# Final stage of a vision-transformer kernel: first normalisation on ACT, exponential read from PSUM, squared norms from the variance

## Chip, cores and metric

One core of one Trainium2 chip. The metric is the device time of the whole kernel in microseconds (us), as the median of the runs.

## The reference, cut to what matters

64 images of 197 tokens with 128 values each go through a patch embedding and four transformer layers. What follows is computed by three stages of the kernel; the change is in the first of them:

```python
h = layernorm(h, norm_w, norm_b)                   # first normalisation of the stage
x = (h - mean) / sqrt(var + 1e-5)                  # second normalisation, no weights
dist2 = max(sq[:, None] + sq[None, :] - 2 * x @ x.T, 0)    # sq = sum(x * x)
attn = softmax(exp(-dist2), axis=-1)
h = h + attn @ x
g = (h - mean) / sqrt(var + 1e-5)                  # third normalisation
out = h + moe(g)                                   # router and 8 experts
```

## The kernel before, in words

A patch stage and four layers fill the first 2588 us. The stage named r_ (for its tiles) follows, then a mixture-of-experts stage. In the r_ stage the 64 images are taken as 32 pairs. A pair is four tiles of 99 partitions by 128 values (98 tokens and the class token, twice per image), held in the resident tile h.

The stage is a software pipeline written out by hand: `slots` (L1301 on) calls each engine's `body(k, j, on)` for k = -8 to 32. `LAGS` says which pair each piece of work takes in slot k: `norm_stats` pair k+8, `norm` k+7, `unit_stats` k+6, `unit` k+5, `turn` k+4, `kernel` k+3, `mix` k+2, `final_stats` k+1, `final` k, `route` k-1. Slots -8 to 0 are written out (the fill), slots 1 to 20 are a loop of five rounds with four slots each, and slots 21 to 32 are written out again (the drain). Engines are tied only by semaphores; each engine runs its pieces in the order of its own body.

Order within a slot:

- POOL (L1345 on): `r_xc` = h - mean (L1362) and `r_g` = xc * rstd (L1367), the third normalisation; `r_yw` = yn * weight (L1373) and h = yw + bias (L1376), the end of the first; `r_nsq` = -sum of squares / 2 (L1381); `r_var` = variance + eps (L1387) and `r_rstd` = var to the power -0.5 (L1391), 12 columns for all three normalisations at once, used in the next slot.
- ACT (L1395 on): copy of the transposed g (`r_gT`, L1400); `r_kern` = exp(2 * dist) (L1406), one instruction of 396 columns per image; copy and square of the transposed u (`r_uT`, L1411 and L1412), called turn below; `r_prob` = exp(kern) (L1418); four squares of u with an accumulator (L1425).
- PE (L1430 on): transposes of g (L1439), 16 instructions that make dots = u u^T - column norms/2 (L1451, L1452), router logits (L1458), transposes of u (L1465), attention times u (L1474).
- DVE (L1480 on): 12 `bn_stats` (L1495); four `r_dist` = min(dots + nsq, 0) out of PSUM (L1505); the first normalisation `r_yn` and the second `r_u` as four `tensor_scalar` each (L1522); 12 `bn_aggr` into `r_mv` (L1536); a copy of the logits (L1541); for each image a reciprocal (L1547) and two additions into h (L1551), called mix below.

The wait that feeds the normalisations, before:

```python
                    if applies:
                        dve.wait_ge(rstd_ready, slot - 1)
```

It stands after the statistics and the distances in DVE's body.

Of the kernel before, what the change touches and what calls it, by code (L numbers as in the profile page):

```python
# [9 lines left out]
def build(nc, A, out):  # L10
# [5 lines left out]
    ALU = mybir.AluOpType  # L16
# [22 lines left out]
    with top:  # L39
# [1207 lines left out]
        with ExitStack() as st:  # L1247
# [18 lines left out]
            square = sb("r_square", [R, 4, D])  # L1266
            sqsum = sb("r_sqsum", [R, NU, 4])
            nsq = sb("r_nsq", [R, NU, 4])
            uT = sb("r_uT", [128, 2, W2])
            uT2 = sb("r_uT2", [128, 2, W2])  # L1270
            dist = sb("r_dist", [R, 2, 2, W])
            kern = sb("r_kern", [R, 2, 2 * W])
# [8 lines left out]
            mv_ready, var_ready, rstd_ready, applied = (sem("r_" + n) for n in ("mv_ready", "var_ready", "rstd_ready", "applied"))  # L1281

            consts, rows_in, st_ready, yn_ready, weighted, normed, u_ready, sq_ready, nsq_ready = (sem("r_" + n) for n in (
                "consts", "rows_in", "st_ready", "yn_ready", "weighted", "normed", "u_ready", "sq_ready", "nsq_ready"))
            uT_ps, uT_ready, uT2_ready, dots_ps, dist_ready, kern_ready, prob_ready, attn_ps, rden_ready, h_done = (sem("r_" + n) for n in (
                "uT_ps", "uT_ready", "uT2_ready", "dots_ps", "dist_ready", "kern_ready", "prob_ready", "attn_ps", "rden_ready", "h_done"))
# [58 lines left out]
            def _(pool):  # L1345
# [11 lines left out]
                def body(k, j, on):  # L1357
# [19 lines left out]
                    if "unit" in on:  # L1377
                        n = k + 5
                        pool.wait_ge(sq_ready, n + 1)
                        wait(pool, dist_ready, n * 2 - 6)  # L1380
                        pool.tensor_tensor(nsq[:, (j + 1) % 4, :], sqsum[:, (j + 1) % 4, :], mhalf[:, 0, :], ALU.mult).then_inc(nsq_ready, 1)  # L1381
                    if {"norm_stats", "unit_stats", "final_stats"} & on:
# [5 lines left out]
                        wait(pool, applied, n - 2)  # L1388
# [6 lines left out]
            def _(act):  # L1395
                def body(k, j, on):
# [4 lines left out]
                    if "kernel" in on:  # L1401
                        for im in range(2):
                            n = k * 2 + (6 + im)
                            act.wait_ge(dist_ready, n + 1)
                            wait(act, prob_ready, n - 1)
                            act.activation(kern[:, im, :], dist[:, im, :, :].rearrange("p t c -> p (t c)"), ACT.Exp, scale=2.0).then_inc(kern_ready, 1)  # L1406
                    if "turn" in on:
# [4 lines left out]
                        act.activation(uT2[:, j % 2, :], ps[:, 0, 0:W2], ACT.Square).then_inc(uT2_ready, 1)  # L1412
                    if "kernel" in on:
                        for im in range(2):
                            n = k * 2 + (6 + im)
                            act.wait_ge(kern_ready, n + 1)
                            wait(act, attn_ps, n - 3)
                            act.activation(prob[:, (j + 1) % 2, im, :], kern[:, im, :], ACT.Exp).then_inc(prob_ready, 1)  # L1418
# [11 lines left out]
            def _(pe):  # L1430
# [3 lines left out]
                def body(k, j, on):  # L1434
# [6 lines left out]
                    if "kernel" in on:  # L1441
# [4 lines left out]
                        for im in range(2):  # L1446
                            wait(pe, dist_ready, n * 2 + (im - 1))
# [671 lines left out]
```

## Time and profile before

| what | us |
|---|---|
| median of 3 runs | 3340.94 |
| the 3 runs | 3315.21, 3340.94, 3346.45 |
| the profiled execution | 3325.19 |
| its span in the profile | 3323.5 |

The span runs from the first to the last instruction; the profiled execution's own time is 1.7 us longer. DVE is the vector engine, ACT the scalar (activation) engine, POOL GpSimd, PE the matrix engine and PEld its weight loads. A row of the timeline merges neighbouring instructions of one kind: its length runs from the first start to the last end, and instructions overlap slightly, so that the next row can start before this one ends. L numbers are lines of the kernel before.

### The profile page before, as it was taken

How to read it: one execution, taken by the hardware profiler on the slowest of the kernel's cores; microseconds unless marked ns; L12 is line 12 of the kernel's file. 1: busy time of each engine (PE TensorE's matmuls, PEld its weight loads, DVE VectorE, ACT ScalarE, POOL GpSimd, SP SyncE). 2: the span in 40 equal slices, each digit the busy share in tenths (PEclk: the TensorE clock that was granted, in tenths of full speed). 3: DMA queues.
4: the chain of work that ended last, by engine and by line, in shares of the span. 5: the costliest groups of instructions: out<-in, count | busy, mean ns of one | idle time of the engine just before them, and what ended most of it. 6: DMA issues, size and time to landing. Idle time of an engine off the chain costs nothing. (4 is left out here: it accounts for less than half of the span.)

```text
span 3323.5 us, 87623 instructions
## 1 busy us (share of the span) xinstructions
PE 2925.8 (88%) x27838; PEld 2147.3 (65%) x27838; DVE 2332.7 (70%) x6246; ACT 1924.3 (58%) x3586; POOL 1596.2 (48%) x1854
## 2 busy tenths in 40 slices
PE   8789999899999999999999999999999577772785
PEld 8656666586666667766666686666668466661453
DVE  7657777786777777777777687777768788877110
ACT  6457777665777766577777566777756233330221
POOL 0245555254555523555554264555413566662577
PEclk9879999998999998999999799999979777785897
DMA  9443333202333320233333023333300011111233
GB/s 333 153 84 83 85 84 90 54 14 59 86 83 89 85 67 6 48 89 83 85 84 90 9 38 76 84 86 89 85 21 1 7 35 35 35 50 5 56 61 39
DMA packets 210663, 228.06 MB, mean 69 GB/s; under 512 B 53920, under 2 KB 196094, under 8 KB 210430
## 3 DMA queue, kind: packets, MB, share of 16 engines
q1 hardware_dynamic: 198840, 216.40, 26.5%
q0 software_dynamic: 11264, 8.66, 2.0%
q8 instruction: 115, 1.88, 0.3%
q14 instruction: 118, 0.97, 0.1%
q10 hardware_dynamic: 326, 0.15, 0.0%
HBM read 50.18 MB, written 17.51 MB: 20 GB/s over the span
## 5 line engine op out<-in xcount | busy, mean ns | idle before, releaser
L1035 DVE TENSOR_REDUCE negmax<-ps 99x4 f32<-99x792 f32 x1024 | 1004.9, 981 | 257.3 <-PE ps L738 251.7
L579 ACT ACTIVATE probs<-ps 99x792 f32<-99x792 f32 x1024 | 847.1, 827 | 334.4 <-PE ps L725 305.4
L725 PE MATMUL ps<-Q,K 49*99 49x198 f32 x4096 | 449.7, 299 | 65.1 <-ACT probs L579 60.5
L782 PE MATMUL ps<-probs,V 99*32 99x198 f32 (+1 forms) x8192 | 468.9, 348 | 0.4 <-ACT probs L579 0.4
L725 PEld LDWEIGHTS ps<-Q,K 49*99 49x99 f32 x4096 | 263.9, 165 | 230.6 <-ACT probs L579 107.1
L738 PE MATMUL ps<-K,Q 48*99 48x198 f32 x4096 | 376.8, 263 | 10.5 <-DVE negmax L1035 7.3
L478 POOL CAST hi<-xqk 128x396 fp32r<-128x396 f32 x256 | 132.7, 518 | 499.5 <-ACT xqk L558 490.0
L738 PEld LDWEIGHTS ps<-K,Q 48*99 48x99 f32 x4096 | 271.3, 166 | 25.1 <-DVE negmax L1035 14.3
L782 PEld LDWEIGHTS ps<-probs,V 99*32 99x32 f32 (+1 forms) x8192 | 219.9, 112 | 100.7 <-issue 4.4
L480 POOL TENSOR_TENSOR lo<-xqk,hi 128x396 fp32r<-128x396 f32 x256 | 268.4, 1048 | 20.5
L906 PEld LDWEIGHTS ps<-wfc,hid 128*99 128x99 f32 x2048 | 236.4, 166 | 33.5 <-issue 17.7
L761 PE MATMUL ps<-yT,wqkv 128*128 128x396 f32 x512 | 245.4, 562 | 3.9 <-ACT xqk L558 2.0
L906 PE MATMUL ps<-wfc,hid 128*99 128x128 f32 x2048 | 246.1, 274 | 0.0
L503 POOL TENSOR_TENSOR var<-mv,eps_t 99x4 f32<-99x4 f32 x128 | 25.9, 202 | 364.9 <-DVE mv L1110 364.9
L892 PE MATMUL ps<-zT,wfc 128*128 128x396 f32 x512 | 200.7, 516 | 0.3 <-DVE bfc L1152 0.3
L646 ACT ACTIVATE hid<-ps,bfc 128x396 f32<-128x396 f32 x256 | 137.1, 586 | 106.4 <-PE ps L892 106.3
L1052 DVE TENSOR_TENSOR h<-ps,h 99x256 f32 (+1 forms) x256 | 108.6, 424 | 114.4 <-PE ps L811 113.9
L794 PE MATMUL ps<-ident,oU 128*99 128x128 f32 x1024 | 181.2, 301 | 0.0
L558 ACT ACTIVATE xqk<-ps,bqkv 128x396 f32<-128x396 f32 x256 | 150.5, 588 | 51.0 <-PE ps L761 50.2
L794 PEld LDWEIGHTS ps<-ident,oU 128*99 128x99 f32 x1024 | 125.4, 172 | 83.1 <-issue 82.9
L458 POOL TENSOR_TENSOR rstd<-mv,eps_t 99x4 f32<-99x4 f32 x128 | 25.5, 199 | 318.1 <-DVE mv L1027 318.1
L811 PE MATMUL ps<-wproj,oT 128*99 128x128 f32 x1024 | 160.3, 280 | 11.7 <-ACT oT L572 7.1
(246 smaller groups left out, 5788.0 us busy)
## 6 DMA issues: line engine op xcount, KB each, us to landing
Q<-hi SPq DMA_DIRECT2D x512, 99.0 KB, 3.3
K<-hi SPq DMA_DIRECT2D x512, 99.0 KB, 3.5
xt<-in_x SPq DMA_DIRECT2D x16, 2352.0 KB, 9.5
Q<-lo SPq DMA_DIRECT2D x256, 99.0 KB, 3.5
K<-lo SPq DMA_DIRECT2D x256, 99.0 KB, 3.5
out_dram<-h SPq DMA_DIRECT2D x64, 98.0 KB
table<-r_g SPq DMA_DIRECT2D x64, 98.0 KB
Q<-mT SPq DMA_DIRECT2D x256, 6.2 KB
```

What stands on the lines that cost most here:

```text
L480: pool.tensor_tensor(lo[:, i, :], xqk[:, i, :], hi[:, i, :].bitcast(f32), ALU.subtract).then_inc(parts_ready, 1)
L558: act.activation(xqk[:, i, :], ps[:, 5, 0:W2], ACT.Identity, bias=bqkv[:, i:i + 1]).then_inc(x_ready, 1)
L579: act.activation(probs[:, 2 * g:2 * g + 2, :], ps[0:R, 0:2, 0:2 * W], ACT.Exp, scale=SCALE).then_inc(probs_ready, 1)
L725: last = pe.matmul(ps[0:R, o, t * W:(t + 1) * W], K[rows, b, c, im * W + t * R:im * W + (t + 1) * R], Q[rows, b, c, im * W:(im + 1) * W], ...
L738: last = pe.matmul(ps[0:R, 2 + o, t * W:(t + 1) * W], Q[rows, b, c, im * W + t * R:im * W + (t + 1) * R], K[rows, b, c, im * W:(im + 1) * ...
L761: pe.matmul(ps[:, 5, 0:W2], wqkv[:, i * D:(i + 1) * D], yT[:, :], start=True, stop=True).then_inc(qk_ps, 1)
L782: last = pe.matmul(ps[32 * i:32 * i + 32, 4, c * W:(c + 1) * W], V[0:rows_k, b, im * 2 + tk, hd, :], probs[0:rows_k, im * HEADS + hd, tk * ...
L794: last = pe.transpose(ps[0:R, 6, (2 * t + c) * 128:(2 * t + c + 1) * 128], oU[:, c * W + t * R:c * W + (t + 1) * R], ident[:, :])
L811: last = pe.matmul(ps[0:R, 6, t * D:(t + 1) * D], oT[:, t * R:(t + 1) * R], wproj[:, :], start=True, stop=True)
L892: last = pe.matmul(ps[:, c, 0:W2], wfc1[:, c * D:(c + 1) * D], zT[:, p % 2, :], start=True, stop=True)
L906: last = pe.matmul(ps[0:R, 4 + 2 * (p % 2), t * D:(t + 1) * D], hid[:, p % 2, c, t * R:(t + 1) * R], wfc2[:, c, :], start=(c == 0), stop=( ...
L1035: dve.tensor_reduce(negmax[:, im, :, :, c].rearrange("p t o -> p o t"), ps[0:R, 2:4, 0:2 * W].rearrange("p o (t c) -> p o t c", t=2), AX.X ...
```

## The change

Four edits, all in this stage.

1. The first normalisation moves from DVE to ACT: four `Identity` activations with scale = rstd and bias = shift. DVE makes shift = -mean * rstd for both normalisations (99x8) at the head of its slot. The second normalisation stays on DVE.
2. The sum of squares is worked out from the variance: DVE makes `half_sq` = -128 * var * rstd and `neg_sq` = half_sq * rstd (99x4 each). ACT's four squares and POOL's `r_nsq` go.
3. ACT takes the exponential straight from PSUM, four instructions of 198 columns with scale 2 and bias `neg_sq`; `r_dist` and its four DVE instructions go.
4. DVE clamps the result at 1 in place, one `tensor_scalar` of 396 columns per image, between ACT's two exponentials.

DVE's wait for `rstd_ready` now stands at the head of its body.

```diff
@@ gpsimd body
-                    if "unit" in on:
-                        n = k + 5
-                        pool.wait_ge(sq_ready, n + 1)
-                        wait(pool, dist_ready, n * 2 - 6)
-                        pool.tensor_tensor(nsq[:, (j + 1) % 4, :], sqsum[:, (j + 1) % 4, :], mhalf[:, 0, :], ALU.mult).then_inc(nsq_ready, 1)
...
-                        wait(pool, applied, n - 2)
+
+                        wait(pool, yn_ready, k + 7 if type(k) is not int else min(k + 7, PAIRS))
+                        wait(pool, u_ready, k + 5 if type(k) is not int else min(k + 5, PAIRS))
+                        wait(pool, sq_ready, k + 5 if type(k) is not int else min(k + 5, PAIRS))
@@ scalar body
                     if "kernel" in on:
+
                         for im in range(2):
                             n = k * 2 + (6 + im)
-                            act.wait_ge(dist_ready, n + 1)
+                            act.wait_ge(dots_ps, n + 1)
+                            act.wait_ge(sq_ready, k + 4)
                             wait(act, prob_ready, n - 1)
-                            act.activation(kern[:, im, :], dist[:, im, :, :].rearrange("p t c -> p (t c)"), ACT.Exp, scale=2.0).then_inc(kern_ready, 1)
+                            for t in range(2):
+                                last = act.activation(kern[:, im, t, :], ps[0:R, 2 + im, t * W:(t + 1) * W], ACT.Exp, scale=2.0,
+                                                      bias=neg_sq[:, (j + 3) % 4, 2 * im + t:2 * im + t + 1])
+                            last.then_inc(kern_ready, 1)
...
+                    if "norm" in on:
+                        n = k + 7
+                        act.wait_ge(shift_ready, k - FIRST)
+                        wait(act, weighted, n - 1)
+                        act.sem_inc(passed, 1)
+                        for t in range(4):
+                            last = act.activation(yn[:, (j + 1) % 2, t, :], h[:, bass.ds(n * 4 + t, 1), :].rearrange("p a d -> p (a d)"), ACT.Identity,
+                                                  scale=rstd[:, (j + 1) % 2, 0, t:t + 1], bias=shift[:, (j + 1) % 2, 0, t:t + 1])
+                        last.then_inc(yn_ready, 1)
                     if "kernel" in on:
                         for im in range(2):
                             n = k * 2 + (6 + im)
-                            act.wait_ge(kern_ready, n + 1)
+                            act.wait_ge(clamped, n + 1)
...
-                    if "unit" in on:
-                        n = k + 5
-                        act.wait_ge(u_ready, n + 1)
-                        wait(act, nsq_ready, n - 3)
-                        wait(act, sq_ready, n)
-                        for t in range(4):
-                            last = act.activation(square[:, t, :], u[:, (j + 1) % 4, t, 0:D], ACT.Square, accum_out=sqsum[:, (j + 1) % 4, t:t + 1])
-                        last.then_inc(sq_ready, 1)
@@ tensor body
-                            wait(pe, dist_ready, n * 2 + (im - 1))
+                            wait(pe, kern_ready, n * 2 + (im - 1))
@@ vector body
                     slot = k - FIRST + 1
                     lns = [(name, i) for name, i in LNS if name + "_stats" in on]
+                    applies = [name for name, i in LNS[:2] if name in on]
+                    if applies:
+                        dve.wait_ge(rstd_ready, slot - 1)
+
+                        if type(k) is not int or k > FIRST + 2:
+                            wait(dve, yn_ready, k + 6 if type(k) is not int else min(k + 6, PAIRS))
+                            wait(dve, u_ready, k + 4 if type(k) is not int else min(k + 4, PAIRS))
+                        dve.scalar_tensor_tensor(shift[:, (j + 1) % 2, :, :], mv[:, (j + 1) % 2, 0:2, :, 0], -1.0, rstd[:, (j + 1) % 2, 0:2, :],
+                                                 ALU.mult, ALU.mult).then_inc(shift_ready, 1)
+                    if "unit" in on:
+
+                        n = k + 5
+                        wait(dve, sq_ready, n)
+                        dve.scalar_tensor_tensor(half_sq[:, :], mv[:, (j + 1) % 2, 1, :, 1], -float(D), rstd[:, (j + 1) % 2, 1, :],
+                                                 ALU.mult, ALU.mult).then_inc(half_ready, 1)
+                        dve.wait_ge(half_ready, n + 1)
+                        wait(dve, kern_ready, n * 2 - 6)
+                        dve.tensor_tensor(neg_sq[:, (j + 1) % 4, :], half_sq[:, :], rstd[:, (j + 1) % 2, 1, :], ALU.mult).then_inc(sq_ready, 1)
...
                     if "kernel" in on:
-                        n = k + 3
-                        dve.wait_ge(nsq_ready, n + 1)
                         for im in range(2):
-                            dve.wait_ge(dots_ps, n * 2 + (im + 1))
-                            wait(dve, kern_ready, n * 2 + (im - 1))
-                            for t in range(2):
-
-                                last = dve.tensor_scalar(dist[:, im, t, :], ps[0:R, 2 + im, t * W:(t + 1) * W],
-                                                         nsq[:, (j + 3) % 4, 2 * im + t:2 * im + t + 1], 0.0, ALU.add, ALU.min)
-                            last.then_inc(dist_ready, 1)
+                            n = k * 2 + (6 + im)
+                            dve.wait_ge(kern_ready, n + 1)
+                            dve.tensor_scalar(kern[:, im, :, :], kern[:, im, :, :], 1.0, None, ALU.min).then_inc(clamped, 1)
+                    if "unit" in on:
+                        n = k + 5
+                        wait(dve, attn_ps, n * 2 - 6)
                         for t in range(4):
-                            last = dve.tensor_scalar(dst[:, t, :], h[:, bass.ds(n * 4 + t, 1), :].rearrange("p a d -> p (a d)"),
-                                                     mv[:, (j + 1) % 2, i, t, 0:1], rstd[:, (j + 1) % 2, i, t:t + 1], ALU.subtract, ALU.mult)
-                        last.then_inc(done, 1)
...
+                            last = dve.tensor_scalar(u[:, (j + 1) % 4, t, 0:D], h[:, bass.ds(n * 4 + t, 1), :].rearrange("p a d -> p (a d)"),
+                                                     mv[:, (j + 1) % 2, 1, t, 0:1], rstd[:, (j + 1) % 2, 1, t:t + 1], ALU.subtract, ALU.mult)
+                        last.then_inc(u_ready, 1)
```

## Rows read from the trace of the kernel before

**Rows 1.** Windows, the stage: length; PE, PEld, DVE, ACT, POOL busy; PEclk; DMA.

```profile
2588.00:2983.00 395.00, 269.31 (x1536) 235.71 (x1536) 328.69 (x1378) 140.93 (x481) 254.00 (x245) 0.77 0.13 34
```

**Rows 2.** Timeline, POOL, one slot; start, length, operation, [idle before].

```profile
2789.11 2.28 POOL L1391 TENSOR_TENSOR r_rstd<-r_var,r_mhalf 99x12 f32<-99x12 f32 x1 [0.17 <-POOL r_var L1387]
2791.65 1.04 POOL L1362 TENSOR_TENSOR r_xc<-h,r_mv 99x512 f32<-99x512 f32 x1 [0.26 <-issue]
2792.77 1.04 POOL L1367 TENSOR_TENSOR r_g<-r_xc,r_rstd 99x512 f32<-99x512 f32 x1
2795.44 1.32 POOL L1373 TENSOR_TENSOR r_yw<-r_yn,r_wnorm 99x512 f32<-99x512 f32 x1 [1.63 <-DVE r_yn L1522]
2797.03 1.28 POOL L1376 TENSOR_TENSOR h<-r_yw,r_bnorm 99x512 f32 x1 [0.27 <-POOL r_yw L1373]
2799.96 0.20 POOL L1381 TENSOR_TENSOR r_nsq<-r_sqsum,r_mhalf 99x4 f32<-99x4 f32 x1 [1.64 <-ACT r_square L1425]
2800.11 0.21 POOL L1387 TENSOR_TENSOR r_var<-r_mv,r_eps_t 99x12 f32<-99x12 f32 x1
2800.49 2.28 POOL L1391 TENSOR_TENSOR r_rstd<-r_var,r_mhalf 99x12 f32<-99x12 f32 x1 [0.17 <-POOL r_var L1387]
...
2814.20 2.28 POOL L1391 TENSOR_TENSOR r_rstd<-r_var,r_mhalf 99x12 f32<-99x12 f32 x1 [0.17 <-POOL r_var L1387]
```

**Rows 3.** Timeline, DVE, the same slot and the start of the next.

```profile
2790.55 2.42 DVE L1495 BATCH_NORM_STATS2 r_stats<-h 99x6 f32 x12 [0.36 <-DVE h L1551]
2792.88 1.40 DVE L1505 TENSOR_SCALAR r_dist<-r_ps,r_nsq 99x198 f32<-99x198 f32 x4
2794.20 1.10 DVE L1522 TENSOR_SCALAR r_yn<-h,r_mv,r_rstd 99x128 f32 x4
2795.22 3.18 DVE L1522 TENSOR_SCALAR r_u<-h,r_mv,r_rstd 99x128 f32 x4
2798.83 0.90 DVE L1536 BATCH_NORM_AGGREGATE r_mv<-r_stats 99x2 f32<-99x6 f32 x12 [0.43 <-DVEq L1528]
...
2804.18 1.07 DVE L1495 BATCH_NORM_STATS2 r_stats<-h 99x6 f32 x5 [2.93 <-issue]
```

**Rows 4.** Timeline, ACT's turn copy and PE, the same slot.

```profile
2795.21 0.49 ACT L1412 ACTIVATE r_uT<-r_ps 128x396 f32<-128x396 f32 x1
...
2795.84 0.98 PE L1451 MATMUL r_ps<-r_uT 128*99 128x198 f32 x2 [1.26 <-ACT r_uT L1412]
...
2801.75 0.54 PE L1465 MATMUL r_ps<-ident,r_u 99*128 99x99 f32 x4
```

**Rows 5.** Timeline, layer stage: a four-element DVE operation meets a POOL cast.

```profile
768.53 0.52 POOL L478 CAST hi<-xqk 128x396 fp32r<-128x396 f32 x1
768.60 0.47 DVE L1116 SCALAR_TENSOR_TENSOR shift<-mv,rstd 99x4 f32<-99x4 f32 x1
```

**Rows 6.** Nearest prices: timeline of L629; lines L572 and L1820 (min/median/max).

```profile
2574.57 0.87 ACT L629 ACTIVATE z<-h,shift,rstd 99x128 f32<-99x128 f32 x2
...
L572 ACT ACTIVATE oT<-ps x256: 329/336/338, 216.7 to 2477.1; 128x198 f32<-128x198 f32 x128
...
L1820 DVE TENSOR_SCALAR pT<-expd,rsum x1: 631/631/631, 2990.0 to 2990.0; 128x792 f32<-128x792 f32 x1
```

**Rows 7.** Timeline, POOL's power operations: fill, ends of the loop, drain.

```profile
2605.20 2.28 POOL L1391 TENSOR_TENSOR r_rstd<-r_var,r_mhalf 99x12 f32<-99x12 f32 x1
...
2613.51 2.28 POOL L1391 TENSOR_TENSOR r_rstd<-r_var,r_mhalf 99x12 f32<-99x12 f32 x1
...
2659.98 2.28 POOL L1391 TENSOR_TENSOR r_rstd<-r_var,r_mhalf 99x12 f32<-99x12 f32 x1
...
2896.06 2.28 POOL L1391 TENSOR_TENSOR r_rstd<-r_var,r_mhalf 99x12 f32<-99x12 f32 x1 [0.17 <-POOL r_var L1387]
...
2939.38 2.28 POOL L1391 TENSOR_TENSOR r_rstd<-r_var,r_mhalf 99x12 f32<-99x12 f32 x1 [0.17 <-POOL r_var L1387]
...
2947.15 2.27 POOL L1391 TENSOR_TENSOR r_rstd<-r_var,r_mhalf 99x12 f32<-99x12 f32 x1 [0.17 <-POOL r_var L1387]
```

More of the change, by code:

```diff
@@ L1265, in build @@
             u = sb("r_u", [R, NU, 4, UW])
-            square = sb("r_square", [R, 4, D])
-            sqsum = sb("r_sqsum", [R, NU, 4])
-            nsq = sb("r_nsq", [R, NU, 4])
+            shift = sb("r_shift", [R, 2, 2, 4])
+            half_sq = sb("r_half_sq", [R, 4])
+            neg_sq = sb("r_neg_sq", [R, NU, 4])
             uT = sb("r_uT", [128, 2, W2])
             uT2 = sb("r_uT2", [128, 2, W2])
-            dist = sb("r_dist", [R, 2, 2, W])
-            kern = sb("r_kern", [R, 2, 2 * W])
+            kern = sb("r_kern", [R, 2, 2, W])
             prob = sb("r_prob", [R, 2, 2, 2 * W])
@@ L1415, in body @@
                             n = k * 2 + (6 + im)
[L1416 removed]
+                            act.wait_ge(clamped, n + 1)
                             wait(act, attn_ps, n - 3)
[L1418 to L1426 removed]
+                            act.activation(prob[:, (j + 1) % 2, im, :], kern[:, im, :, :].rearrange("p t c -> p (t c)"), ACT.Exp).then_inc(prob_ready, 1)
                 slots(act, body)
@@ L1508, in body @@
-                    applies = [(name, i) for name, i in LNS[:2] if name in on]
-                    if applies:
-                        dve.wait_ge(rstd_ready, slot - 1)
-                    for name, i in applies:
-                        n = k + LAGS[name]
-                        if name == "norm":
-                            wait(dve, weighted, n - 1)
-                            dst, done = yn[:, (j + 1) % 2, :, :], yn_ready
-                        else:
-                            wait(dve, attn_ps, n * 2 - 6)
-                            wait(dve, sq_ready, n - 3)
-                            dst, done = u[:, (j + 1) % 4, :, 0:D], u_ready
-                        for t in range(4):
-                            last = dve.tensor_scalar(dst[:, t, :], h[:, bass.ds(n * 4 + t, 1), :].rearrange("p a d -> p (a d)"),
-                                                     mv[:, (j + 1) % 2, i, t, 0:1], rstd[:, (j + 1) % 2, i, t:t + 1], ALU.subtract, ALU.mult)
-                        last.then_inc(done, 1)
@@ L1525, in body @@
-                    if applies:
-                        dve.wait_ge(done, k + LAGS[applies[-1][0]] + 1)
-                    if type(k) is not int or k > FIRST:
-                        dve.sem_inc(applied, 1)
+                            n = k * 2 + (6 + im)
[4 more added lines that the diff above has]
+                        wait(dve, attn_ps, n * 2 - 6)
+                        for t in range(4):
+                            last = dve.tensor_scalar(u[:, (j + 1) % 4, t, 0:D], h[:, bass.ds(n * 4 + t, 1), :].rearrange("p a d -> p (a d)"),
+                                                     mv[:, (j + 1) % 2, 1, t, 0:1], rstd[:, (j + 1) % 2, 1, t:t + 1], ALU.subtract, ALU.mult)
+                        last.then_inc(u_ready, 1)
@@ L1529, in body @@
                     if lns:
                         dve.wait_ge(st_ready, slot)
-                        wait(dve, applied, slot - 2)
+                        wait(dve, shift_ready, min(slot - 1, PAIRS + 2) if type(slot) is int else slot - 1)
+                        wait(dve, sq_ready, min(k + 6, PAIRS) if type(k) is int else k + 6)
+                        wait(dve, u_ready, min(k + 6, PAIRS) if type(k) is int else k + 6)
                         wait(dve, centred, k)
```

10 lines of the change are left out of this document (5 added, 5 removed).

## The prediction

> **What bounds the kernel now.** I read the windows view first, then POOL's timeline, DVE's, and those of ACT and PE. The stage takes 395 us, 12% of the span. DVE is busy 329 of them, POOL 254, PE 269, ACT 141 [rows 1]. Only this stage is edited, so 1% of the kernel (33 us, about what a measurement of this kernel can tell from no change) is 8% of the stage.
>
> A slot is best counted from the end of POOL's power operation, which I call P. In the slot shown P is 2789.11 + 2.28 = 2791.39, and the next is 2802.77: 11.4 us. Over the 20 slots of the loop P goes from 2662.26 to 2898.34, 236.1 us or 11.8 per slot [rows 2, 7]; the mean is higher because every fourth slot, which closes the loop, takes 13.7 (2802.77 to 2816.48) [rows 2]. DVE is the bound: it starts the statistics at 2790.55, before P, and has its next operation waiting nearly throughout; the gaps are 0.36 and 0.43 us [rows 3]. Nobody waits for rstd: the normalisation that needs it starts at 2794.20, 2.8 us after P. In the loop-closing slot DVE alone stands still 2.93 us before the statistics [rows 3].
>
> One thing in DVE's rows is not work. Four yn take 1.10 us and four u 3.18, though both are the same operation on the same sizes [rows 3]. POOL's yw (2795.44 to 2796.76) and h (2797.03 to 2798.31) lie on the u [rows 2]. So two of four u sit out a POOL operation, 2.1 us per slot. A tiny DVE operation does so too: a four-element one that began 0.07 us after a POOL cast of 0.52 took 0.47 and ended with it [rows 5]. The distances, which read PSUM, lay on r_g without loss (1.40 us for four) [rows 2, 3].
>
> **The change part by part.** *DVE loses* the distances (2792.88 to 2794.20, 1.32 us) and yn (to 2795.22, 1.02) [rows 3]. *It gains* two clamps of 396 columns. No such row exists; 792 columns from SBUF took 0.631 and 128 take about 0.33 (1.10 for four that follow each other by 0.255) [rows 3, 6], so 0.45 us each by the line between them, 0.8 for both with overlap. Bounds: 0.33 (a 128-column one) and 0.63 each. It gains three small operations (shift, half_sq, neg_sq), 0.15 to 0.2 us each with their waits when nothing is in the way; the nearest row is the hindered one, 0.47 [rows 5], and if it meets xc or g it waits up to 1.04 [rows 2]. I take the collision, for the reason below. Counted as work alone DVE saves 1.0 us per slot.
>
> *But the wait for rstd moves ahead of everything.* Before, statistics, distances and yn ran while the power operation finished. Now a loop closes every slot: P, small operations, statistics, clamps, u, aggregation, var and power, next P. What lies behind aggregation on DVE (logits and mix, about 1.7 us: 2799.73 to 2801.25) is hidden behind POOL's 2.7 us from 2800.11 to 2802.77 [rows 2, 3], with nearly 1 us of DVE idle. A gain counts only if this loop gets shorter.
>
> The loop walked through, times from P:
> - POOL runs xc 0.26 to 1.30 and g 1.38 to 2.42, as now [rows 2].
> - DVE wakes, passes two more waits (each piece of the kind costs about 0.1: 0.43 for four before the aggregation [rows 3]), and runs shift about 0.2 to 0.35, just ahead of xc. half_sq comes after another wait, meets xc and ends at 1.4; neg_sq waits for it, meets g and ends at 2.5.
> - Statistics 2.7 to 5.1 (2.42 us [rows 3]).
> - ACT runs the four Identity from 0.35: two took 0.87 at 0.49 each [rows 6], so four take 1.64, end 2.0. That is before g ends, so yw runs 2.45 to 3.76 and h 4.03 to 5.3 [rows 2]. Both lie on statistics and harm nothing; the first clamp meets the end of h.
> - Clamps to 5.9, four u (now free of POOL) to 6.95, the gap of 0.43, aggregation to 8.25 [rows 3], var and power 2.7 [rows 2]: next P at 10.95.
>
> So a plain slot goes from 11.35 to 10.95. Of the 2.3 us taken off and the 2.1 of collisions avoided, most come back as 2.2 of small operations held up, 0.8 of clamps, and the end of the power operation that DVE now waits for. In the loop-closing slot DVE comes back 2.93 us after its mix [rows 3], about P + 2.0 instead of P + 0.2; shift meets the end of g (2.5), yn ends at 4.15, yw and h run 4.2 to 7.05 and fall on the clamps and the first u; the same sum gives 12.5 (before 13.7). Mean (3 x 10.95 + 12.5)/4 = 11.3 against 11.8: 20 slots save 9 us.
>
> *Fill.* There is no xc and g, but also less to hide behind. Slots -7 and -6 are POOL's chain alone: P + 1.95 (yn by ACT in place of DVE), 2.7 for yw and h, 2.7 for var and power, 7.35 where DVE's yn gave about 6.5: +1.6 for both. Slots -5 to -2 took 8.31 (2607.48 to 2615.79) [rows 7]; statistics of two kinds end at 2.3, u and clamps run into yw and h (1.95 to 4.7), and the walk gives 8.9, 8.9, 9.6, 9.6: +3.8. Slot -1 gains 0.9. Together +4.5. *Drain.* Slots 21 to 24 stay within 0.3. Slot 25 took 7.76 (2941.66 to 2949.42) [rows 7] because DVE did not wait for P; now neg_sq ends 2.5, eight statistics 4.3, clamps 5.0, u 6.0, aggregation 7.0, P 9.7: +1.9, and slot 26 the same. From slot 27 nothing waits at the head and POOL's own sequence (xc, g, var, power, 5.0) sets the time in both. Together +3.8.
>
> *Costs that I put at nothing.* ACT loses squares and gains 1.64 of Identity; four exponentials of 198 columns out of PSUM stand near 0.336 each [rows 6], 1.3 against about 1.1; ACT is busy 36% [rows 1] and the cover holds as long as its turn ends before P. PE's chain to it: g ends P + 2.42, transposes 0.5, dots and logits 5.9 (2795.84 to 2801.75, with the granted clock at its lower level of 1.2 GHz for much of it: mean 0.77 in the stage), transposes 0.54, turn 0.9 [rows 1, 4]: P + 10.4 against 11.3 when shift is there. With that 0.9 us of cover gone, yn would start late and push h into the clamps. POOL's nsq (0.20 [rows 2]) goes from behind the wait, inside the sum. Waits added to POOL ahead of the power are for things done a slot earlier. Exp and Identity ask for no table load: L629 shows Identity between gelu's and no load.
>
> Sum: -9 + 4.5 + 3.8 = about -1 us. The profiled 3325.2 becomes 3324; applied to the median, 3340.9 becomes 3340. (The profiled execution lies 16 us under the median and within the three runs shown.)
>
> **A rule against the change.** The four-element row was held for the length of the POOL operation [rows 5]; distances out of PSUM were not held [rows 2, 3]. The Trainium skill ("SBUF — State Buffer", section "Who interferes with whom") states it as an exclusive lock between GpSimd and any VectorE instruction in a two-port mode or with two SBUF inputs. By that rule this change replaces four operations that cannot collide by two clamps and three small ones that all can. The trace agrees for the row named; the walk with no lock at all is the third rival.
>
> **Rivals.**
> - *Shift itself falls behind xc* (decides: whether it starts later than P + 0.26). Then shift ends 1.33, yn 3.0, yw and h run 3.05 to 5.9, half_sq goes behind g, the clamps wait for h: P at 11.5, mean with the closing slots 11.75. The loop saves 1, drain's slots 21 to 24 cost 2 more: 3350, slower than before. For it: the margin is 0.05 us and in the loop waits are on registers. Against: in the fill yn started 0.03 us after the power operation.
> - *All three small operations slip in before xc.* Statistics 0.7 to 3.1, clamps collide with yw, u with h (until 5.65), aggregation to 7.8, P at 10.5, mean 11.0: -16 in the loop, -1 in the drain, +4.5: 3328.
> - *No collisions for these operations at all.* P at about 9.1 (DVE's 0.75 + 2.35 + 0.8 + 1.05 + 1.3 + 2.7), where POOL's 8.1 and PE's 9 us per slot are near too. Mean 9.6, -44 in the loop and -7 in the drain: 3290. Against: rows 2, 3 and 5.
> - *The change doesn't do what it says:* an Identity or Exp that reloads ACT's tables each slot. It would add some us per slot and 1% or more; no row speaks for it.
>
> **How the numbers follow.** Forecast (same within 1%, 3340) 0.5; shift behind xc (3350) 0.2; small ones slip in (3328) 0.15; no collisions (3290) 0.08; anything that adds over 1 us per slot 0.07. The runs before spread 31 us, so each case carries some 12 us either way. Range 3304 to 3368. Faster by over 1% comes from the no-collision case and a part of the third: 0.13; slower by over 1%: 0.09; within: 0.78.
>
> **What would show it.** In the profile after: plain slots of 10.5 to 11.5 between power operations; neg_sq with a duration near 1 us or ending with g; four u in 1.1 us instead of 3.18; DVE idle just under 1 us ahead of shift; slots 25 and 26 longer than before; statistics right after neg_sq. Wrong if plain slots fall under 10 us, or if ACT's Identity starts much later than P + 0.4 because of its turn.

## The result, and the profile after

| | us |
|---|---|
| before, in the same comparison (20 runs) | 3330.75 (3309.88 to 3346.45) |
| after (20 runs) | 3299.99 (3289.76 to 3314.20) |
| ratio after / before, 95% interval | 0.9913 [0.9890, 0.9936] |
| span of the profiled executions | 3323.5 before, 3312.2 after |

The change is faster by 0.9%. The prediction said no change, with a range from 3304 up. In the profiled execution of after the stages ahead of this one took 18 us longer than in that of before, so spans compare badly; from here on a stage is measured from the P of slot -8 to the P of slot 30 (P is the end of POOL's power operation; between P of one slot and P of the next lies what is called that slot). Before it took 382.0 us, after 354.3: 27.7 less, of the 30.8 by which the medians differ.

The windows view of this stretch, before and then after, columns as in [rows 1]:

```profile
2594.44:2976.47 382.03, 266.42 (x1523) 233.30 (x1523) 325.85 (x1362) 140.43 (x480) 247.06 (x234) 0.77 0.13 34
2612.41:2966.70 354.29, 245.98 (x1523) 221.41 (x1523) 272.07 (x1272) 168.09 (x416) 244.14 (x202) 0.83 0.14 37
```

DVE is busy 54 us less, ACT 28 more, POOL 3 less. PE, with the same 1523 matmuls, is busy 20 us less at a granted clock of 0.83 instead of 0.77; no run here separates what the clock adds. POOL's timeline for one plain slot, from P = 2784.74 + 2.28 = 2787.02 to 2797.20, with power operations of the fill and of the ends of the loop (as [rows 2, 7]):

```profile
2610.14 2.27 POOL L1388 TENSOR_TENSOR r_rstd<-r_var,r_mhalf 99x12 f32<-99x12 f32 x1
...
2680.90 2.28 POOL L1388 TENSOR_TENSOR r_rstd<-r_var,r_mhalf 99x12 f32<-99x12 f32 x1 [0.17 <-POOL r_var L1381]
...
2784.74 2.28 POOL L1388 TENSOR_TENSOR r_rstd<-r_var,r_mhalf 99x12 f32<-99x12 f32 x1 [0.17 <-POOL r_var L1381]
2787.28 1.04 POOL L1361 TENSOR_TENSOR r_xc<-h,r_mv 99x512 f32<-99x512 f32 x1 [0.26 <-issue]
2788.40 1.04 POOL L1366 TENSOR_TENSOR r_g<-r_xc,r_rstd 99x512 f32<-99x512 f32 x1
2789.40 1.27 POOL L1372 TENSOR_TENSOR r_yw<-r_yn,r_wnorm 99x512 f32<-99x512 f32 x1
2790.94 1.42 POOL L1375 TENSOR_TENSOR h<-r_yw,r_bnorm 99x512 f32 x1 [0.27 <-POOL r_yw L1372]
2794.54 0.21 POOL L1381 TENSOR_TENSOR r_var<-r_mv,r_eps_t 99x12 f32<-99x12 f32 x1 [2.18 <-DVE r_mv L1539]
2794.92 2.28 POOL L1388 TENSOR_TENSOR r_rstd<-r_var,r_mhalf 99x12 f32<-99x12 f32 x1 [0.17 <-POOL r_var L1381]
...
2887.83 2.28 POOL L1388 TENSOR_TENSOR r_rstd<-r_var,r_mhalf 99x12 f32<-99x12 f32 x1 [0.17 <-POOL r_var L1381]
```

DVE's timeline for the same slot, and for the head of a loop-closing one (as [rows 3]):

```profile
2787.05 0.17 DVE L1496 SCALAR_TENSOR_TENSOR r_shift<-r_mv,r_rstd 99x8 f32<-99x8 f32 x1 [1.01 <-POOL r_rstd L1388]
2787.14 0.15 DVE L1502 SCALAR_TENSOR_TENSOR r_half_sq<-r_mv,r_rstd 99x4 f32<-99x4 f32 x1
2787.43 0.91 DVE L1506 TENSOR_TENSOR r_neg_sq<-r_half_sq,r_rstd 99x4 f32<-99x4 f32 x1
2788.26 2.40 DVE L1516 BATCH_NORM_STATS2 r_stats<-h 99x6 f32 x12
2790.59 0.62 DVE L1522 TENSOR_SCALAR r_kern<-r_kern 99x396 f32<-99x396 f32 x2
2791.13 2.08 DVE L1527 TENSOR_SCALAR r_u<-h,r_mv,r_rstd 99x128 f32 x4
2793.56 0.91 DVE L1539 BATCH_NORM_AGGREGATE r_mv<-r_stats 99x2 f32<-99x6 f32 x12 [0.35 <-DVE r_u L1527]
...
2807.60 0.17 DVE L1496 SCALAR_TENSOR_TENSOR r_shift<-r_mv,r_rstd 99x8 f32<-99x8 f32 x1 [1.44 <-POOL r_rstd L1388]
2807.71 1.01 DVE L1502 SCALAR_TENSOR_TENSOR r_half_sq<-r_mv,r_rstd 99x4 f32<-99x4 f32 x1
2808.86 0.98 DVE L1506 TENSOR_TENSOR r_neg_sq<-r_half_sq,r_rstd 99x4 f32<-99x4 f32 x1
```

And ACT's, with the turn copies of [rows 4] and the new Identity:

```profile
2786.93 0.49 ACT L1414 ACTIVATE r_uT<-r_ps 128x396 f32<-128x396 f32 x1
2787.45 1.65 ACT L1421 ACTIVATE r_yn<-h,r_shift,r_rstd 99x128 f32 x4
```

What to see. DVE's order around the wait is the one predicted: it stands idle 1.01 us for the power operation, shift starts 0.03 us after P, the small operations, statistics, clamps, u and the aggregation follow, then var and power (2.73 us). neg_sq takes 0.91 instead of 0.15, because it starts inside xc and ends with it (2788.34 and 2788.32). But half_sq slipped in ahead of xc, so g holds up nobody, and a plain slot takes 10.18 us. In the slot behind each of the loop's four returns (called closing here, as in the prediction) shift comes 0.22 after P, half_sq meets xc and neg_sq meets g, as the walk had it for the plain slots with 10.95; that slot takes 10.81. In the plain slot the first u starts inside h (2790.94 to 2792.36) and ends only with it; the walk had put h ahead of all u. So the four u take 2.08 us, where the prediction's sign was 1.1.

| part, us between power ends | before | after | difference | predicted |
|---|---|---|---|---|
| fill, slots -7 to 0 | 67.8 | 70.8 | +3.0 | +4.5 |
| 20 slots of the loop | 236.1 | 206.9 | -29.2 | -9 |
| slots 21 to 24 | 43.3 | 40.5 | -2.8 | 0 |
| slots 25 to 30 | 34.8 | 36.1 | +1.2 | +3.8 |

### The profile page after: what moved, and what is told of

Read it like the earlier page. It is cut to its first block and busy times, and to the rows that moved or that the text cites. A ratio compares the mean times of both kernels' runs of the same rounds, so it can differ in the third digit from the quotient of the medians.

```text
span 3312.2 us, 87488 instructions
## 1 busy us (share of the span) xinstructions
PE 2923.1 (88%) x27838; PEld 2147.5 (65%) x27838; DVE 2279.5 (69%) x6152; ACT 1952.2 (59%) x3522; POOL 1593.2 (48%) x1822
## 5 line engine op out<-in xcount | busy, mean ns | idle before, releaser
L811 PE MATMUL ps<-wproj,oT 128*99 128x128 f32 x1024 | 162.0, 282 | 11.3 <-ACT oT L572 7.1
```

What stands on the lines that cost most here:

```text
L811: last = pe.matmul(ps[0:R, 6, t * D:(t + 1) * D], oT[:, t * R:(t + 1) * R], wproj[:, :], start=True, stop=True)
```

## The experiments

Medians, and ratios to before with 95% intervals; the medians of before beside them were 3336 to 3337. "Stage" is the stretch of the table (382.0 before, 354.3 after).

**Edit 1 alone.** On before: ACT's Identity after the turn; DVE makes the 99x4 shift where its yn stood, behind statistics and distances.

```diff
-                            wait(dve, weighted, n - 1)
-                            dst, done = yn[:, (j + 1) % 2, :, :], yn_ready
...
+                            dve.scalar_tensor_tensor(shift[:, (j + 1) % 2, :], mv[:, (j + 1) % 2, 0, :, 0], -1.0, rstd[:, (j + 1) % 2, 0, :],
+                                                     ALU.mult, ALU.mult).then_inc(shift_ready, 1)
```

> The kernel before with the first edit alone: yn by four Identity on ACT, shift (99x4) by DVE where its yn stood, the wait for rstd left behind the distances. Theory A (DVE's work and the POOL operations it sits out set the slot): a plain slot loses 1.02 us of yn and gains 0.15, the u still meet POOL, so 10.2 to 10.6 us between power operations instead of 11.35; the loop-closing slot keeps its extra 2.3 us if the loop's code is still long. Theory B (the move of the wait is what pays): nearly nothing, 11.2 or more. Kernel: ratio 0.992 to 0.997 by A, 0.999 by B.

Measured 3294.15, 0.9870 [0.9850, 0.9891], stage 338.3: a larger gain than the whole change, and a miss for both theories, as A had 10.2 to 10.6 and a long closing slot. Plain slots take 9.9, closing ones 10.0. DVE's timeline, and ACT's Identity:

```profile
2787.30 2.42 DVE L1506 BATCH_NORM_STATS2 r_stats<-h 99x6 f32 x12 [1.23 <-POOL h L1377]
2790.95 0.20 DVE L1527 SCALAR_TENSOR_TENSOR r_shift<-r_mv,r_rstd 99x4 f32<-99x4 f32 x1
2791.07 1.83 DVE L1533 TENSOR_SCALAR r_u<-h,r_mv,r_rstd 99x128 f32 x4
2792.35 1.64 ACT L1421 ACTIVATE r_yn<-h,r_shift,r_rstd 99x128 f32 x4
```

DVE does not wait for rstd. The ring is another one: statistics wait for POOL's h, h for yn, and yn starts late. The shift is ready at 2791.15, but Identity starts at 2792.35, right behind ACT's exponentials of the distances and its turn: the last 1.2 us are ACT's.

**Edits 3 and 4 alone.** On before: exponential from PSUM with a bias, two clamps in place of four distances; ACT keeps its squares, which POOL now multiplies by -1.

```diff
-                                last = dve.tensor_scalar(dist[:, im, t, :], ps[0:R, 2 + im, t * W:(t + 1) * W],
-                                                         nsq[:, (j + 3) % 4, 2 * im + t:2 * im + t + 1], 0.0, ALU.add, ALU.min)
...
+                            dve.tensor_scalar(kern[:, im, :, :], kern[:, im, :, :], 1.0, None, ALU.min).then_inc(clamped, 1)
```

> The kernel before with the exponential from PSUM and the clamp alone; squares stay on ACT, POOL multiplies them by -1. DVE loses 1.32 us of distances and gains 0.62 of clamps as measured after the change. Theory A: 10.65 us per plain slot if the clamps meet no POOL operation, up to 11.6 if they do, since at their place in the slot POOL runs xc and g (so that the edit alone may give nothing). Theory C (the edit pays by itself whatever it meets): 10.65. Kernel: ratio 0.994 by C, 0.996 to 1.002 by A.

Measured 3328.35, 0.9989 [0.9969, 1.0010], stage 377.6: no difference that the kernel's time shows, as theory A had it. The timeline of both engines shows why the clamps, 0.62 us in after, save nothing here:

```profile
2797.44 1.04 POOL L1368 TENSOR_TENSOR r_g<-r_xc,r_rstd 99x512 f32<-99x512 f32 x1
...
2797.56 1.41 DVE L1506 TENSOR_SCALAR r_kern<-r_kern 99x396 f32<-99x396 f32 x2
```

Clamps out of SBUF that start inside g end 0.49 after it and cost 1.41, what the four distances out of PSUM cost beside g [rows 3].

**Edit 2 alone.** On before: half_sq and neg_sq on DVE ahead of its yn; ACT's squares and POOL's nsq go.

```diff
+                        dve.scalar_tensor_tensor(half_sq[:, :], mv[:, (j + 1) % 2, 1, :, 1], -0.5 * D, rstd[:, (j + 1) % 2, 1, :],
+                                                 ALU.mult, ALU.mult).then_inc(half_ready, 1)
...
+                        dve.tensor_tensor(nsq[:, (j + 1) % 4, :], half_sq[:, :], rstd[:, (j + 1) % 2, 1, :], ALU.mult).then_inc(nsq_ready, 1)
```

> The kernel before with the sum of squares from the variance alone: two small operations more on DVE behind the wait for rstd, no squares on ACT, no multiplication on POOL. DVE is the bound, ACT is not: theory A says 0.2 to 0.5 us more per plain slot (11.5 to 11.9), a ratio of 1.001 to 1.004. Rival: ACT's squares and POOL's multiplication were in the chain to the power operation, and a slot gets 0.2 to 1 us shorter.

Measured 3351.94, 1.0039 [1.0016, 1.0062], stage 395.7: the slower side, as work added to the engine that bounds. Most plain slots took 11.75 (11.5 to 11.9 expected); why its closing slots took 15.0, 1.3 more than in before, was not settled.

**The loop-closing slot: DVE's loop written out on before.** All other engines keep their loops.

```diff
+                if flat:
+                    for k in range(1, PAIRS + 1):
+                        body(k, k % 4, on(k))
+                    return
...
-                slots(dve, body)
+                slots(dve, body, flat=True)
```

> The kernel before with DVE's 20 loop slots written out (the other engines keep their loops). Theory F (DVE's 2.9 us without work in every fourth slot are the way back to the head of a loop whose code is too long to be at hand): no slot of 13.7 us is left, and all take 10.9 like the ones written out, so the 20 slots take about 218 us instead of 236, ratio 0.993 to 0.996. Rival (DVE waits there for another engine): every fourth slot stays some 2 us longer.

Measured 3318.57, 0.9947 [0.9931, 0.9963], stage 363.7. No slot of 13.7 is left; all take 10.7 to 11.3, and the 20 slots 218.2 for 236.1. So the 2.93 us in [rows 3] belong to DVE's return to its loop's head (theory F).

**The same slot from the other side: 32 tiny memsets more in after's loop.** Eight at the end of each slot, 0.17 us for all eight, where DVE is idle anyway.

```diff
+                    if type(k) is not int:
+                        for i in range(8):
+                            dve.memset(pad[:, 8 * j + i:8 * j + i + 1], 0.0)
```

> The changed kernel with eight one-column fills per loop slot at the end of DVE's body, where DVE stands idle for 1 us: 32 more instructions in DVE's loop (299 in the trace become 331), no other work. Theory F (the length of the loop's code decides whether its head must be fetched again): the four ways back cost DVE 2.8 us again instead of 0.3, the loop-closing slot goes from 10.81 to about 12.5, the plain ones stay at 10.18; the 20 loop slots go from 206.9 to about 214, ratio to the kernel before 0.993 to 0.994. Rival (the stall went because another edit removed what DVE waited for): closing slots stay at 10.8, 207 us.

Measured 3320.26, 0.9949 [0.9925, 0.9973]. Plain slots stay at 10.18, closing ones go from 10.81 to 12.45. DVE's timeline at the head of a plain and of a closing slot:

```profile
2801.81 0.17 DVE L1497 SCALAR_TENSOR_TENSOR r_shift<-r_mv,r_rstd 99x8 f32<-99x8 f32 x1 [0.89 <-POOL r_rstd L1389]
...
2813.41 1.01 DVE L1497 SCALAR_TENSOR_TENSOR r_shift<-r_mv,r_rstd 99x8 f32<-99x8 f32 x1 [2.42 <-issue]
```

With the return in place the closing slot takes what was predicted, 12.5, and in the way predicted: shift (at P + 1.45, where the walk had 2.0) meets g, and yw and h follow a late yn. What a return costs, from the branch to DVE's next record, goes by the number of DVE's records in one round of the loop, waits and register instructions among them: 299 to 303 give 0.26 us (after, edit 1 alone and six more); 306, 314, 323, 328 and 331 give between 2.7 and 3.4 us. The page's list of queues goes with it, here of after:

```profile
q14 instruction: 98, 0.79, 0.1%
```

That queue, which carries instructions, moved 97 to 99 packets in every kernel with the short return, 117 or 118 in every one with the long one, and 103 in the kernel with DVE's loop written out, whose code is longer and has no return. The Trainium skill ("Runtime: NRT & Kernel Launch", section "Instruction fetch mechanics") says that a taken branch to a target outside the two pages of instructions that an engine holds stalls it on a fetch; the packets and the step between 303 and 306 agree, the pages themselves no run shows.

**The rstd wait behind the statistics, in after.** Statistics first; then the wait, shift, half_sq and neg_sq.

```diff
+                    if lns:
+                        ...
+                        last.then_inc(st_ready, 1)
                     if applies:
                         dve.wait_ge(rstd_ready, slot - 1)
...
-                    if lns:
-                        ...
```

> The changed kernel with the group that begins with the wait for rstd (shift, half_sq, neg_sq) moved behind the statistics, where that wait stood before. Theory G (the changed kernel's slot is the chain power operation, statistics, clamps, u behind h, aggregation): with the statistics ahead of the wait the chain loses 2.4 us and DVE's own work with what it sits out is next, 9.0 to 9.6 us per plain slot instead of 10.18, ratio 0.980 to 0.986. Rival (ACT's normalisation must start early, as in the change): yn comes late, h late, and a slot stays at 10 us or grows.

Measured 3280.50, 0.9841 [0.9794, 0.9888], stage 332.4. The fill gives back 9 us (61.6 for 70.8). In the loop slots take 9.9 and 10.1 in turn, above the range expected. DVE's timeline for two slots, and POOL's yw in the second:

```profile
2780.45 1.00 DVE L1513 SCALAR_TENSOR_TENSOR r_half_sq<-r_mv,r_rstd 99x4 f32<-99x4 f32 x1
2781.59 0.98 DVE L1517 TENSOR_TENSOR r_neg_sq<-r_half_sq,r_rstd 99x4 f32<-99x4 f32 x1
2782.49 1.71 DVE L1522 TENSOR_SCALAR r_kern<-r_kern 99x396 f32<-99x396 f32 x2
2784.12 2.07 DVE L1527 TENSOR_SCALAR r_u<-h,r_mv,r_rstd 99x128 f32 x4
...
2791.84 0.79 DVE L1507 SCALAR_TENSOR_TENSOR r_shift<-r_mv,r_rstd 99x8 f32<-99x8 f32 x1
2792.55 0.15 DVE L1513 SCALAR_TENSOR_TENSOR r_half_sq<-r_mv,r_rstd 99x4 f32<-99x4 f32 x1
2792.83 0.16 DVE L1517 TENSOR_TENSOR r_neg_sq<-r_half_sq,r_rstd 99x4 f32<-99x4 f32 x1
2792.96 0.64 DVE L1522 TENSOR_SCALAR r_kern<-r_kern 99x396 f32<-99x396 f32 x2
2793.52 1.11 DVE L1527 TENSOR_SCALAR r_u<-h,r_mv,r_rstd 99x128 f32 x4
2794.64 1.27 POOL L1372 TENSOR_TENSOR r_yw<-r_yn,r_wnorm 99x512 f32<-99x512 f32 x1 [2.04 <-ACT r_yn L1421]
```

In one slot all four groups meet a POOL operation (5.8 us together), in the next none of these does (2.1). Yet the two slots are about as long: in the second the rival came true. Its shift stands behind the statistics and is held by g, so Identity starts 2.7 us after P, yw waits 2.04 us for it, and the power operation follows h directly. The stage is 21.9 us shorter than in after: 9.1 of them in the fill, 4.8 behind the loop and only 8.0 over its 20 slots, where collisions in one slot and the late yn in the other take most of what the later wait frees.

**Aggregation right behind the statistics, in after.** The ring of the wait then lacks clamps and u.

```diff
                         last.then_inc(st_ready, 1)
+                    if lns:
+                        dve.wait_ge(st_ready, slot)
+                        ...
+                        last.then_inc(mv_ready, 1)
                     if "kernel" in on:
```

> The changed kernel with DVE's aggregation moved ahead of the clamps and the second normalisation, right behind the statistics. Theory G: variance and power then only wait for POOL's own h (P + 5.4), so the next P is at P + 8.1; DVE's work with the operations it sits out is 8.5 to 9; 8.2 to 9.0 us per plain slot, ratio 0.975 to 0.981. Rival (DVE's total with what it sits out is already the bound at 10.18): no change.

Measured 3260.64, 0.9783 [0.9747, 0.9819], stage 308.8, most plain slots 8.91 (five of the loop's 9.1 to 9.4): by and large what was expected. So the aggregation's place behind clamps and u did bound after: with the aggregation ahead of them, 1.3 us of 10.2 come off the slot, with not one instruction less. That is half of the 2.5 us which they filled in after. The rest goes to another wait: DVE reaches shift late, shift meets xc, and yw waits 0.92 for yn. The timeline, with the power operation that u runs beside:

```profile
2779.06 1.26 POOL L1372 TENSOR_TENSOR r_yw<-r_yn,r_wnorm 99x512 f32<-99x512 f32 x1 [0.92 <-ACT r_yn L1421]
2780.67 0.91 DVE L1527 BATCH_NORM_AGGREGATE r_mv<-r_stats 99x2 f32<-99x6 f32 x12 [0.19 <-DVE r_stats L1516]
2782.32 1.10 DVE L1538 TENSOR_SCALAR r_u<-h,r_mv,r_rstd 99x128 f32 x4
2782.35 2.28 POOL L1388 TENSOR_TENSOR r_rstd<-r_var,r_mhalf 99x12 f32<-99x12 f32 x1 [0.17 <-POOL r_var L1381]
```

**The same edit with edit 1 alone.** There the ring is through h, and the aggregation pushes the shift back.

```diff
+                    if lns:
+                        dve.wait_ge(st_ready, slot)
+                        ...
+                        last.then_inc(mv_ready, 1)
                     if "kernel" in on:
```

> The kernel of the first experiment (before, with the first normalisation on ACT alone) with DVE's aggregation right behind the statistics. Its slot of 9.9 us is, by theory H, a ring: h of POOL, statistics, distances, shift, ACT's exponentials and turn, yn, yw, h. The aggregation (0.9 us and its waits) then lies in the ring: 10.8 to 11.1 us, slower. Rival (the edit pays for itself as it did in the changed kernel): 9.2 or less.

Measured 3326.77, 0.9961 [0.9934, 0.9988], stage 368.0; slots of 10.95 to 11.1, as expected, where edit 1 alone has 9.9. DVE's timeline:

```profile
2791.09 2.42 DVE L1506 BATCH_NORM_STATS2 r_stats<-h 99x6 f32 x12 [2.72 <-POOL h L1377]
```

Its statistics now wait 2.72 us for h instead of 1.23. One edit, two signs: which of the two rings a kernel has decides.

**Edit 1 alone with shift and Identity early.** Shift right behind the statistics, Identity ahead of ACT's exponentials.

```diff
+                    if "norm" in on:
+                        dve.wait_ge(rstd_ready, slot - 1)
+                        ...
+                        dve.scalar_tensor_tensor(shift[:, (j + 1) % 2, :], mv[:, (j + 1) % 2, 0, :, 0], -1.0, rstd[:, (j + 1) % 2, 0, :],
+                                                 ALU.mult, ALU.mult).then_inc(shift_ready, 1)
                     if "kernel" in on:
```

> The kernel of the first experiment (before, with the first normalisation on ACT alone) with shift straight behind the statistics and ACT's four Identity ahead of its exponentials. Its slot of 9.9 us is, by theory H, the chain h, statistics, distances, shift, exponentials and turn, yn, yw, h: it loses 1.3 us of distances and 1.3 us of ACT's wait, and DVE's sum of about 8.6 us, or up to 2 more where u meets POOL, is next: 8.8 to 9.4 us, ratio 0.975 to 0.982. Rival (DVE's sum is what the 9.9 are): no change.

Measured 3295.65, 0.9878 [0.9850, 0.9905], plain slots 9.81: a miss, hardly better than edit 1 alone. The wait for h is gone (DVE's idle time ahead of the statistics fell from 1.23 to 0.34), but shift now meets xc, u meets h, and POOL has a new wait:

```profile
2795.09 0.94 DVE L1511 SCALAR_TENSOR_TENSOR r_shift<-r_mv,r_rstd 99x4 f32<-99x4 f32 x1
2801.78 0.20 POOL L1382 TENSOR_TENSOR r_nsq<-r_sqsum,r_mhalf 99x4 f32<-99x4 f32 x1 [0.81 <-ACT r_square L1436]
```

From Identity (2796.32) to the squares of u (until 2801.60) ACT has no idle time, and nsq, which stands ahead of var and the power operation, waits for the squares. The number is the rival's, but DVE is busy 8.8 of a slot's 9.9 us: the trace speaks for ACT's row of work, which no run here shortened, and not for DVE's sum.

**half_sq later by one memset and its wait, in after.** It was to fall behind xc's start, for the double hold of the prediction.

```diff
+                        dve.memset(pad[:, :], 0.0).then_inc(pad_ready, 1)
+                        dve.wait_ge(pad_ready, n + 1)
```

> The changed kernel with a small fill and a wait between shift and half_sq, so that half_sq begins when POOL's xc has begun, as the prediction had it. The prediction's walk: half_sq held to P + 1.4, neg_sq by g to P + 2.5, plain slots 10.95 us; with the durations measured since, 10.6. Rival (such a hold is hidden, because u waits for POOL's h anyway): 10.2 as in the changed kernel.

Measured 3321.93, 0.9945 [0.9921, 0.9968]. In the loop half_sq (2785.19) still got in at the very start of xc (2785.19), so the plain slots, 10.2, decide nothing; the memset also lifted the loop to 306 instructions, and closing slots went to 12.3. In the written-out slots 21 to 24, 10.50 against 10.20, it did fall behind (both engines):

```profile
2912.13 1.04 POOL L1362 TENSOR_TENSOR r_xc<-h,r_mv 99x512 f32<-99x512 f32 x1 [0.17 <-issue]
2912.22 0.97 DVE L1505 SCALAR_TENSOR_TENSOR r_half_sq<-r_mv,r_rstd 99x4 f32<-99x4 f32 x1
2913.23 0.16 DVE L1509 TENSOR_TENSOR r_neg_sq<-r_half_sq,r_rstd 99x4 f32<-99x4 f32 x1
2913.34 1.04 POOL L1367 TENSOR_TENSOR r_g<-r_xc,r_rstd 99x512 f32<-99x512 f32 x1 [0.17 <-POOL r_xc L1362]
```

Held by xc, it left neg_sq just the gap before g, so this is one hold in another place, and not the double one. The slot grew by 0.3, all of it in POOL's h, which took 1.76 beside both clamps and the first u for 1.47 in after. The double hold is seen in after's own closing slots (and in every second slot of the kernel with the later wait); in a plain slot of after no run made it.

**half_sq and neg_sq in DVE's idle time, in after.** At the end of the body, for the next exponential.

```diff
-                        dve.tensor_tensor(neg_sq[:, (j + 1) % 4, :], half_sq[:, :], rstd[:, (j + 1) % 2, 1, :], ALU.mult).then_inc(sq_ready, 1)
                     if lns:
...
+                        dve.tensor_tensor(neg_sq[:, (j + 1) % 4, :], half_sq[:, :], rstd[:, (j + 1) % 2, 1, :], ALU.mult).then_inc(sq_ready, 1)
```

> The changed kernel with half_sq and neg_sq at the end of DVE's slot, where DVE stands idle and POOL runs only the power operation. Theory G (the hold of neg_sq is hidden: without it the clamps come earlier, meet yw, and the u still wait for h until P + 5.35): plain slots stay near 10.2. Rival (each hold costs its length): 0.9 us less, 9.3.

Measured 3294.69, 0.9858 [0.9822, 0.9893], stage 347.3, plain slots 10.14 for 10.18. DVE's timeline:

```profile
2781.43 2.42 DVE L1507 BATCH_NORM_STATS2 r_stats<-h 99x6 f32 x12 [0.17 <-issue]
2783.76 1.44 DVE L1513 TENSOR_SCALAR r_kern<-r_kern 99x396 f32<-99x396 f32 x2
2785.12 2.08 DVE L1518 TENSOR_SCALAR r_u<-h,r_mv,r_rstd 99x128 f32 x4
```

Statistics start 0.37 after P (2781.06) instead of 1.24, and still a plain slot wins nothing: the clamps come early enough to meet yw (1.44 for 0.62), and the first u waits for h (2784.98 + 1.37) as before. In the plain slots of after, then, neg_sq's 0.9 us is hidden (theory G): POOL's sequence g, yw, h sets when u can run. The 7.0 us that the stage is shorter than in after lie elsewhere: 3.0 in the fill, and most of the rest in the closing slots, where the double hold goes (10.24 for 10.81).

**Both moves together, in after:** aggregation behind the statistics; half_sq and neg_sq, taken from the head, directly behind u.

```diff
                         last.then_inc(u_ready, 1)
+                    if "unit" in on:
+                        ...
+                        dve.tensor_tensor(neg_sq[:, (j + 1) % 4, :], half_sq[:, :], rstd[:, (j + 1) % 2, 1, :], ALU.mult).then_inc(sq_ready, 1)
```

> The kernel with aggregation first and, besides, half_sq and neg_sq behind the second normalisation, where POOL runs the power operation. In the former DVE is the bound at 8.9 us and holds neg_sq 0.8 us behind g. Theory A: 8.0 to 8.3 us per plain slot, where POOL's own 8.1 us is next; ratio 0.972 to 0.976. Rival (PE and ACT's turn set the 8.9): 8.9.

Measured 3257.17, 0.9753 [0.9719, 0.9787], stage 302.7, slots of 8.05 to 9.64 in the loop (mean 8.85) where 8.0 to 8.3 were expected. It is the fastest of the kernels, though its interval overlaps that of the one with the aggregation alone. The rival (8.9) comes nearest, and the trace speaks for it. POOL, and ACT's turn and Identity, in a slot with P at 2774.90:

```profile
2776.38 0.49 ACT L1414 ACTIVATE r_uT<-r_ps 128x396 f32<-128x396 f32 x1
2776.76 1.64 ACT L1421 ACTIVATE r_yn<-h,r_shift,r_rstd 99x128 f32 x4
2778.55 1.27 POOL L1372 TENSOR_TENSOR r_yw<-r_yn,r_wnorm 99x512 f32<-99x512 f32 x1 [1.21 <-ACT r_yn L1421]
```

The power operation follows POOL's own h here, and in each of the 20 slots of the loop the length is 8.0 to 8.2 us and yw's wait for yn, which is 0.04 to 1.57. Identity starts right behind ACT's turn in each; in some of them the shift is late as well, held by xc. No run moved the turn, so how much each of the two holds is not shown.

## Why the prediction was wrong

DVE's order around the wait was foreseen. Which of the small operations would be held, what u would meet and what a return costs were not, and all misses that matter lay on one side. The sum said 1 us less and the stage gave 27.7. Of the 27 us between them 11.6 lie in the 15 plain slots of the loop, 6.8 in its four closing slots, 1.5 in its first slot, 5.4 behind the loop and 1.5 in the fill.

- *Plain slot* ("half_sq comes after another wait, meets xc and ends at 1.4; neg_sq waits for it, meets g and ends at 2.5"). This step failed, and weighs most: 10.95 forecast, 10.18 measured. half_sq was put behind another wait of 0.1 us and so into xc; it began 0.14 us ahead of xc. Statistics end 3.64 after P instead of 5.1: 1.46 less. Clamps took 0.55 of the slot instead of 0.8. Against that, u then met h, 1.0 us that the walk didn't have. With 0.1 from the gap ahead of the aggregation this is the 0.8 us. The limit changed with it: in the walk DVE's own chain reached u after h, in the kernel the first u waits for h, at P + 5.34. The rival in which all the small ones slip in had that collision of u with h, and 10.5.
- *Loop-closing slot* ("In the loop-closing slot DVE comes back 2.93 us after its mix [rows 3] ... the same sum gives 12.5"). This step failed too. The return was taken over as a constant, and it depends on how long DVE's loop code is: 323 records in a round before, 299 after. Measured 10.81; with the return put back 12.45. In before the four returns take 2.74 to 2.96 us, in after 0.26: some 10.3 us less of standing still in the loop, of which after, where idle time hides a part, would pay 6.6 (213.5 for 206.9). The mean took every fourth slot as closing, five of 20, where five rounds have four returns; slot 1 took 10.98.
- *Where neg_sq's hold counts.* The walk put it on the path in full, 1.1 us. Taken out of the plain slot, where it is the only hold, it gave 0.04 us; taken out of the closing slot together with that of half_sq, 0.57.
- *Fill.* Forecast slot by slot 7.35, 7.35, 8.9, 8.9, 9.6, 9.6; measured 7.27, 7.41, 8.75, 8.76, 9.32, 9.32. Slot -1 gained its 0.9, and slot 0, which the walk left as it was, 0.6. The sum was 1.5 us too high.
- *Drain.* Slots 21 to 24 were 10.20, 10.20, 10.20, 9.93 for 10.8, 11.0, 11.0, 10.5: the same plain slot, so -2.8 instead of nothing. Slots 25 and 26 were to grow by 1.9 us each and grew by 0.4 and 0.5 (to 8.12 and 7.50): again neg_sq alone was held, and half_sq was not.
- *Costs put at nothing* held. Four Identity took 1.65 (1.64 forecast). ACT's turn, which was to end before P, ended at P + 0.4 in the slot shown, and Identity started right behind it at P + 0.43 instead of P + 0.35; yn still ended at 2.08, before g did, so it cost nothing here. The lines view of ACT has one table load, of 1.3 us, in the whole stage.
- *The base.* The median of three runs, 3340.94, stood 10 us above that of the twenty in the comparison. The forecast of no change would have come to about 3330 on that base, and its range would have begun at about 3294, below the 3300 measured. The sum missed by some 27 us on either base.

As to the parts: edit 1 alone takes 43.7 us off the stage. About 9 of them are the shorter return, by an estimate from the four closing slots of before, which are 2.1 to 2.5 us longer than its plain ones, where those of edit 1 alone are not. The other edits together with the moved wait give 16 back. They do so through the order in the ring and not through their work: the two kernels that only reorder after show it, the one with the wait behind the statistics (stage 332.4) and the one with the aggregation first (308.8).

## What to carry to other kernels

Where engines close a ring, find its members by order, not by busy time: moving 12 tiny aggregations ahead of two clamps and four u took 39 us off after, more than the whole change, and the same move in the other ring cost 33. Before a stall at a loop's end is carried over to a changed kernel, ask what it hangs on; a few instructions more or less can switch it on or off. Small operations that another engine can hold up are priced by the moment they start, so a walk should give both outcomes wherever its margin is a tenth of a microsecond.

## What was not expected of the hardware

- DVE's return to the head of its loop: 0.26 us in the eight kernels with up to 303 records of DVE in a round, 2.7 to 3.4 us in the five with 306 and more.
- Not every POOL operation holds DVE. Four u ran at full pace (1.10 us) inside the 2.28 us power operation of 12 columns in the kernel with the aggregation first, while xc and g of 512 columns held operations of four and eight columns to their end (0.15 to 0.17 became up to 1.01), and yw and h, as wide, a clamp or a u (0.34 became 1.2 to 1.4). The Trainium skill ("SBUF — State Buffer", section "Who interferes with whom") speaks of an exclusive lock, held for the whole instruction; the 512-column rows agree, the power operation's doesn't.
- POOL is held in turn: h took 1.42 us where it began inside a clamp (2790.94) and 1.76 where both clamps lay on its start, against the 1.28 of [rows 2].
- In before a slot written out is shorter than the same slot in the loop: 10.8 to 11.0 against 11.3, and 10.7 to 11.3 with DVE's loop written out. In after it is not (10.20 against 10.18): there the first u waits for POOL's h.
